# The down projection of the last 256 tokens with tokens as the stationary operand, its weights by rows from a second fp8 copy, and its norm along the rows

## The chip, the cores and the metric

The kernel runs on all 8 cores of one Trainium2 chip. Each core computes one of 8 sequences of 2048 tokens alone; no core waits for another. The metric is the device time of the slowest core, in microseconds (us). TensorE (PE in the profile) multiplies matrices; its weight loads are listed apart (PEld). VectorE is DVE, ScalarE is ACT, GpSimd is POOL, SyncE is SP. POOL and SP also issue the transfers (DMA).

## The reference

Per sequence, with 2048 channels, an inner width of 4096 and a feed-forward width of 6144:

```
x2  = x + layernorm(mixer(layernorm(x)))            # mixer: two projections, a scan over tokens, a projection
g   = silu((ln(x2) @ q(gate_w)) * gate_scale)       # q(.): rounded to fp8
u   =      (ln(x2) @ q(up_w))   * up_scale
f   = ((g * u) @ q(down_w)) * down_scale            # 6144 -> 2048: the down projection
out = x2 + layernorm(f)                             # per token, over its 2048 channels
```

This case is about the last two lines, for the last 256 of the 2048 tokens.

## The kernel before, in words

The tokens are worked in two halves of 1024 (h = 0, 1). Activations lie with channels on the 128 partitions and tokens along the free dimension, so a matmul has a 128x128 tile of weights as its stationary operand and up to 512 tokens as its moving one, and its result has 128 channels by tokens. The stages of each engine's program are written out by hand, in order: B (both input projections, convolution, scan) and C (output projection) of each half, then D(0) (gate and up projections, 48 tiles of 128 of the 6144), E(0) (down projection, 16 output tiles of 128 channels, each over 48 inner tiles), D(1), E(1). Each engine takes its instructions strictly in the order written, and waits on semaphores that the others raise.

The stages around the change:

- **D(1)**: POOL loads one weight tile `wD` (f32 in memory, cast to fp8 on the way: 2 MB read, 512 KB written) for each of 48 steps, into three buffers (L352). A tile may be loaded when the step three before it is done. SP meanwhile stores the first half's results and loads the residual `x2all` of the second half (16 tiles, L469).
- **E(1)** in two passes over the output tiles, `PASS`: first tokens 0 to 767 of the half (16 tiles of 48 x (512+256) columns), then tokens 768 to 1023 (16 tiles of 48 matmuls of 256 columns, L766). Both read the same fp8 copy `wd8` of the down weights, which stage E(0) left in memory: one load `wE` of 768 KB for each tile, three buffers (L374). ACT evicts each tile with its scale (L1006) and squares it (L1017); DVE adds tile and square to `acc_s` and `acc_q` (L1340, L1345).
- The mean and variance per token are sums over channels, so over partitions: TensorE multiplies `acc_s` and `acc_q` with a matrix of ones (L781 to L784 for the first pass, L791 and L792 for the second).
- During the second pass DVE finishes the 16 tiles of the first pass (`final_1`): times `r_b`, minus `mr_b`, plus `x2all` (L1251, L1253, L1255), into one of two buffers `ost_1`; SP stores each (384 KB, L473). A tile waits for the store of the tile two before it. They stand in DVE's program between the sums of the second pass, at most two in a step.
- `last_pass` finishes the second pass: 48 small matmuls with the identity add residual, mean and the scaled tiles (L730, L744, L746), ACT and DVE copy the 16 tiles out (L1027, L1318, L1321), SP stores them (128 KB each, L481).

## Time and profile before

| | us |
|---|---|
| device time, median of 3 runs | 3438.37 (3436.39 to 4074.87) |
| the profiled execution: its own time | 3438.9 |
| its span, slowest core (core 7) | 3437.4 |
| spans of the 8 cores | 3432.7 to 3437.4 |
| PE busy | 3391.4 (99% of the span) |
| DVE busy | 1313.4 (38%) |
| ACT busy | 873.3 (25%) |
| POOL busy | 198.3 (6%) |

The span runs from the first to the last instruction of one core; the execution's own time is 1.5 us longer. Starts in a timeline are us from the span's start. "Releaser" is what ended an engine's idle time. The landing of a transfer is counted from its issue. "PEclk" is the clock that was granted to TensorE, as a share of its full 2.4 GHz.

### The profile page before, as it was taken

What the parts mean: (1) busy time and instruction counts of PE and PEld (TensorE: products, weight loads), DVE (VectorE), ACT (ScalarE), POOL (GpSimd) and SP (SyncE); (2) the same over time, 40 slices, a digit from 0 to 9 for tenths busy, and PEclk for the clock granted to TensorE, in tenths of its full rate; (3) what the DMA queues carried; (4) which work ended last, traced back from release to release, by engine and by line L of the source; (5) the groups of instructions that cost most, each with busy time, mean ns of one, the idle gap of its engine ahead of it and who ended that gap; (6) DMA issues with size and microseconds to landing.
All of it is one profiled execution on the core that took longest, in us unless ns stands there. A gap on an engine that the chain in (4) does not pass through costs nothing.

```text
span 3437.4 us, 40133 instructions; the slowest of 8 cores (3432.7 to 3437.4 us)
## 1 busy us (share of the span) xinstructions
PE 3391.4 (99%) x16492; PEld 1617.8 (47%) x16492; DVE 1313.4 (38%) x1337; ACT 873.3 (25%) x853; POOL 198.3 (6%) x313
## 2 busy tenths in 40 slices
PE   6999999999999999999999999999999999999998
PEld 3444444444444444444444444444444444446667
DVE  4777775537777774042442210111122200001115
ACT  4555552235555521122111100111100000001112
POOL 0111100001111000000000000000000000000000
PEclk9999999999999999999999999999999999999999
DMA  7444449744444595544665456555466744431126
GB/s 162 74 74 74 74 74 193 150 74 74 74 74 74 95 193 89 45 39 38 100 92 59 39 41 88 77 77 67 34 86 101 117 39 40 39 46 56 47 68 197
DMA packets 66565, 279.66 MB, mean 81 GB/s; under 512 B 7888, under 2 KB 10064, under 8 KB 53072
## 3 DMA queue, kind: packets, MB, share of 16 engines
q0 software_dynamic: 34704, 188.78, 44.5%
q1 hardware_dynamic: 31680, 88.32, 8.4%
q8 instruction: 132, 2.16, 0.3%
q14 instruction: 49, 0.40, 0.0%
HBM read 528.74 MB, written 37.75 MB: 165 GB/s over the span
## 4 chain that ended last, share of the span: by engine, by line
PE 97%; DMA 2%; DVE 1%; issue 0%; ACT 0%; SPq 0%; DVEq 0%; ACTq 0%
PE P L494 86%; PE P L766 8%; PE P L501 1%; DMA out<-ost 1%; DMA xt<-xt 1%; PE P L559 1%; PE P L634 0%; PE P L632 0%; DVE ost L1255 0%; DVE ff L1253 0%; DVE ff L1251 0%; DVE cbuf L1124 0%; PE P L618 0%; PE P L615 0%; SPq L391 0%
## 5 line engine op out<-in xcount | busy, mean ns | idle before, releaser
L494 PE MATMUL P<-ln,wB 128*128 128x512 bf16 x3968 | 866.9, 379 | 0.4 <-DVE mr_b L1049 0.4
L494 PE MATMUL P<-ln,wD 128*128 128x512 bf16 x3072 | 663.9, 379 | 0.0
L494 PE MATMUL P<-attn,wD 128*128 128x512 bf16 x3072 | 663.5, 379 | 0.0
L494 PEld LDWEIGHTS P<-ln,wB 128*128 128x128 bf16 x3968 | 388.1, 98 | 469.2 <-issue 1.5
L1246 DVE SCALAR_TENSOR_TENSOR fuse<-P,usc_s,gtmp 128x1024 bf16<-128x1024 f32 x96 | 123.3, 1284 | 1060.9 <-PE P L494 1060.9
L494 PEld LDWEIGHTS P<-ln,wD 128*128 128x128 fp8e4 x3072 | 300.6, 98 | 363.8 <-issue 2.3
L494 PEld LDWEIGHTS P<-attn,wD 128*128 128x128 fp8e4 x3072 | 300.6, 98 | 363.1 <-issue 1.1
L494 PE MATMUL P<-comb,wC 128*128 128x512 bf16 x2048 | 443.3, 379 | 0.8 <-ACT attn L933 0.8
L1124 DVE SCALAR_TENSOR_TENSOR cbuf<-P,chanv_s,cbuf 128x1023 f32<-128x1023 f32 (+2 forms) x192 | 246.1, 1282 | 241.4 <-ACT cbuf L885 227.8
L965 ACT ACTIVATE gtmp<-P,gsc_s 128x1024 bf16<-128x1024 f32 x96 | 107.0, 1115 | 895.3 <-PE P L494 895.3
L766 PE MATMUL P<-fuse,wE 128*128 128x256 bf16 (+1 forms) x2304 | 333.8, 308 | 0.0
L494 PE MATMUL P<-fuse,wE 128*128 128x512 bf16 x1536 | 331.7, 379 | 0.0
L494 PEld LDWEIGHTS P<-comb,wC 128*128 128x128 bf16 x2048 | 200.3, 98 | 243.5 <-issue 2.9
L766 PEld LDWEIGHTS P<-fuse,wE 128*128 128x128 fp8e4 x2304 | 225.4, 98 | 108.3
L494 PEld LDWEIGHTS P<-fuse,wE 128*128 128x128 fp8e4 x1536 | 150.3, 98 | 181.2
L830 ACT ACTIVATE sqb<-attn 128x1024 f32<-128x1024 bf16 x60 | 63.3, 1055 | 267.7 <-DVE attn L1224 152.2
L352 POOL DMA_DIRECT2D wD<-wgu x96 | 50.7, 528 | 1306.1 <-PE P L494 1290.1
L885 ACT ACTIVATE cbuf<-P,chanv_s 128x1024 f32<-128x1024 f32 x64 | 77.0, 1204 | 189.9 <-PE P L494 185.1
L1071 DVE TENSOR_TENSOR acc_q<-acc_q,sqb 128x1024 f32<-128x1024 f32 x90 | 110.2, 1225 | 34.6 <-ACT sqb L830 34.6
L1067 DVE TENSOR_TENSOR acc_s<-acc_s,ff 128x1024 f32<-128x1024 f32 x14 | 17.2, 1226 | 255.9 <-ACT ff L993 255.9
L893 ACT ACTIVATE Xb<-cbuf 128x1024 bf16<-128x1024 f32 x64 | 67.4, 1052 | 144.5 <-DVE cbuf L1132 73.2
L58 ACT ACT_TABLE_LOAD x79 | 101.4, 1283 | 2.5 <-PEq L63 1.1
(121 smaller groups left out, 1630.6 us busy)
## 6 DMA issues: line engine op xcount, KB each, us to landing
wB<-wig POOLq DMA_DIRECT2D x64, 1024.0 KB, 9.9
wD<-wgu POOLq DMA_DIRECT2D x96, 512.0 KB, 10.0
wE<-wd POOLq DMA_DIRECT2D x48, 768.0 KB, 6.3
wC<-wo POOLq DMA_DIRECT2D x32, 1024.0 KB, 11.5
xf<-x SPq DMA_DIRECT2D x32, 512.0 KB, 11.1
wd<-wE SPq DMA_DIRECT2D x16, 768.0 KB, 3.2
xt<-xt SPq DMA_DIRECT2D x8, 1024.0 KB, 17.5
xq<-x SPq DMA_DIRECT2D x16, 512.0 KB, 12.3
```

The source lines that it names most:

```text
L58: return eng.add_instruction(mybir.InstLoadActFuncSet(name=nc.get_next_instruction_name(), act_func_set_id=idx, ins=[], outs=[]))
L352: g.dma_start(wD[n % 3][:, :], wgu_h[i]).then_inc(w_in[n % 3], 16)
L494: mm = t.matmul(ps[:, sub * TS:(sub + 1) * TS], w[:, w0 + k * 128:w0 + (k + 1) * 128], mov[:, k * TH + sub * TS:k * TH + (sub + 1) * TS], ...
L501: return t.matmul(P[pair][:, sub * TS:(sub + 1) * TS], w[:, off + k * 128:off + (k + 1) * 128], ln1[:, k * TH + sub * TS:k * TH + (sub + 1 ...
L766: mm = t.matmul(bank[:, c:e], wE[n % 3][:, k * 128:(k + 1) * 128], fuse[:, k * TH + c0 + c:k * TH + c0 + e], start=(k == 0), stop=(k == NI ...
L830: s.activation(sqb[:, :], src, AF.Square).then_inc(s_sq, 1)
L885: s.activation(tok(cbuf, cc % 2), P[cc % 2][:, :], AF.Identity, bias=cv(5, cc), scale=cv(9, cc)).then_inc(s_tap, 1)
L893: s.activation(tok(Xb, cc % 4), tok(cbuf, cc % 2), AF.Silu).then_inc(s_X, 1)
L965: s.activation(tok(gtmp, i % 2), P[2 * i % 3][:, :], AF.Silu, scale=gsc[:, i:i + 1]).then_inc(s_si, 1)
L1071: v.tensor_add(acc_q[:, :], acc_q[:, :], sqb[:, :]).then_inc(v_aq, 1)
L1124: v.scalar_tensor_tensor(cbuf[:, c0 + sh:c0 + TH], pj[:, 0:TH - sh], cv(6 + k, cc), cbuf[:, c0 + sh:c0 + TH], ALU.mult, ALU.add).then_inc( ...
L1246: v.scalar_tensor_tensor(tok(fuse, i), P[(2 * i + 1) % 3][:, :], usc[:, i:i + 1], tok(gtmp, i % 2), ALU.mult, ALU.mult).then_inc(v_fu, 1)
```

## The change

The first pass of E(1) stays (its sums now stand alone, as `LN_F1`). The second is computed the other way round. A second copy of the down weights, `wdn8`, is made by rows of the inner dimension, in D(1): 48 transfers from memory to memory, each reads 1 MB of f32 and writes 256 KB of fp8, issued by POOL behind each `wD` load. In the last pass the stationary operand is 128 tokens of `fuse` (bf16) and the moving one 512 output channels of `wdn8` (fp8); the result has 128 tokens on the partitions. The weights come in 16 slabs, of three inner tiles each (768 KB, in runs of 2 KB), and all 8 PSUM banks accumulate at once: two groups of 128 tokens by four banks of 512 channels. The first two banks that the first pass still uses are taken last, so slabs 0 to 2 are worked for group 0 first and for group 1 behind the totals.

The norm is then along the free dimension: DVE scales each bank with `dsr` (the down scales on all partitions, a new load of 1 MB) and takes its statistics; ACT makes the inverse deviation of each token and normalizes; DVE adds the residual `x2t`, which SP has loaded with two transposing transfers; SP stores 8 pieces of 256 KB to a second output `outl`, which the host puts in its place. DVE finishes all 16 tiles of the first pass (`final_1`) before it turns to the banks. The identity and its matmuls are gone.

```diff
             def stage_d(h):
@@
                     g.dma_start(wD[n % 3][:, :], wgu_h[i]).then_inc(w_in[n % 3], 16)
+                    if h == 1:
+                        g.dma_start(wdn8_h[i], wdn_h[i]).then_inc(wdn8_out, 16)
@@ stage_e1, POOL
-                    g.dma_start(wE[n % 3][:, :], wd8_h[j % NDC]).then_inc(w_in[n % 3], 16)
+                    if j == NDC:
+                        g.wait_ge(wdn8_out, 16 * NIC)
+                    if j < NDC:
+                        g.dma_start(wE[n % 3][:, :], wd8_h[j]).then_inc(w_in[n % 3], 16)
+                    else:
+                        g.dma_start(bass.AP(wE[n % 3], 0, [[FI, 128], [D, 3], [1, D]]),
+                                    bass.AP(wdn8_h.tensor, (j - NDC) * 3 * 128 * D,
+                                            [[D, 128], [128 * D, 3], [1, D]])
+                                    ).then_inc(w_in[n % 3], 16)
@@ sync_program
+            y.wait_ge(t_u, NH * NIC)
+            for g in range(NGR):
+                c = TH + TA + g * 128
+                y.dma_start_transpose(x2t[:, g * D:(g + 1) * D], x2scr_h[:, c:c + 128]
+                                      ).then_inc(x2t_in[g], 16)
             for d in range(NDC):
+                if d == 1:
+                    y.wait_ge(t_d, 2 * NDC + 4)
+                    y.dma_start(dsr[:, :], bass.AP(dsr_h.tensor, 0, [[0, 128], [1, D]])
+                                ).then_inc(dsr_in, 16)
                 y.wait_ge(v_fin, 3 * (NDC + d + 1))
-                y.dma_start(out_h[d * 128:(d + 1) * 128, TH:TH + 768],
...
+            for g in range(NGR):
+                for b in range(4):
+                    y.wait_ge(v_ol, 4 * g + b + 1)
+                    y.dma_start(outl_h[g * 128:(g + 1) * 128, b * TS:(b + 1) * TS],
+                                lastq(yt, g, b)).then_inc(outl_out, 16)
@@ tensor_program
+            def last_mm(q, g, b):
+                n = ITEM_E[1] + NDC + q
+                for m in range(3):
+                    k = 3 * q + m
+                    c = k * TH + TA + g * 128
+                    mm = t.matmul(last_bank(g, b), fuse[:, c:c + 128],
+                                  wE[n % 3][:, m * D + b * TS:m * D + (b + 1) * TS],
+                                  start=(k == 0), stop=(k == NIC - 1))
+                return mm
+            def stage_e1_last():
+                for q in range(3):
+                    slab(q)
+                    for b in range(4):
...
+                        last_mm(q, 0, b)
+                    if q == 1:
+                        totals_first()
+                t.wait_ge(v_m, 2 * PART[LN_F1] + 1)
+                for q in range(2):
+                    last_mm(q, 1, 0)
+                    last_mm(q, 1, 1)
+                t.wait_ge(v_m, 2 * PART[LN_F1] + 2)
+                for q in range(2):
+                    last_mm(q, 1, 2)
+                    last_mm(q, 1, 3).then_inc(t_d, 1)
+                for b in range(4):
+                    mm = last_mm(2, 1, b)
+                mm.then_inc(t_d, 1)
+                for q in range(3, NDC - 2):
+                    slab(q)
+                    for g in range(NGR):
+                        for b in range(4):
+                            mm = last_mm(q, g, b)
+                    mm.then_inc(t_d, 1)
+                slab(NDC - 2)
+                slab(NDC - 1)
+                for g in range(NGR):
+                    for b in range(4):
+                        last_mm(NDC - 2, g, b)
+                        last_mm(NDC - 1, g, b).then_inc(t_bk, 1)
@@ vector_program
+            def last_stats(g):
+                for b in range(4):
+                    n = 4 * g + b
+                    v.wait_ge(t_bk, n + 1)
+                    v.tensor_mul(lastq(fft, g, b), last_bank(g, b), dsr[:, b * TS:(b + 1) * TS]
+                                 ).then_inc(v_fb, 1)
+                    v.wait_ge(v_fb, n + 1)
+                    v.bn_stats(bstl[:, 24 * g + 6 * b:24 * g + 6 * b + 6], lastq(fft, g, b)
+                               ).then_inc(v_bnl, 1)
...
+            def stage_e1():
...
                 for d in range(NDC):
+                    if d >= 2:
+                        v.wait_ge(out1_out[d % 2], 16 * (d // 2))
+                    final_1(d)
+                v.wait_ge(dsr_in, 16)
+                last_stats(0)
+                last_stats(1)
+                last_residual(0)
+                last_residual(1)
```

How the order moves, at three places. First SP, from the residual's load on (`ost_109` and `ost_107` are `ost_1` before and now). Before:

```order
L469 DMA x2all<-x2scr 128x1024 [waits x2_out1]
L469 DMA x2all<-x2scr 128x1024 x15
L473 DMA out<-ost_109 128x768 [waits v_fin] x16
L481 DMA out<-ost_110 128x256 [waits s_fin] x9
L481 DMA out<-ost_110 128x256 [waits v_fin]
```

Now:

```order
L497 DMA x2all<-x2scr 128x768 [waits x2_out1]
L497 DMA x2all<-x2scr 128x768 x15
L502 DMA_TRANSPOSE x2t<-x2scr 128x2048 [waits t_u]
L502 DMA_TRANSPOSE x2t<-x2scr 128x2048
L510 DMA out<-ost_107 128x768 [waits v_fin]
L507 DMA dsr_s<-dsr 128x2048 [waits t_d]
L510 DMA out<-ost_107 128x768 [waits v_fin] x15
L516 DMA outl<-yt 128x512 [waits v_ol] x8
```

Two transposing loads stand ahead of the first store, and the second store stands behind a wait for TensorE and the load of `dsr`.

Second PE, at the start of the last pass (`P0` to `P3` are the four double banks, `wE0` to `wE2` the weight buffers). Before, one row for each output tile, with the totals behind the first:

```order
L766 MATMUL P2<-fuse_74,wE2_67 128x256 [waits w_in2,s_ff]
L766 MATMUL P2<-fuse_74,wE2_67 128x256 x47
L781 MATMUL P3<-acc_s_93,ones_f_54 128x512 [waits v_as,v_aq,s_ff,v_m]
L782 MATMUL P3<-acc_s_93,ones_f_54 128x256
L783 MATMUL P0<-acc_q_94,ones_f_54 128x512
L784 MATMUL P0<-acc_q_94,ones_f_54 128x256
L766 MATMUL P2<-fuse_74,wE0_65 128x256 [waits w_in0,s_ff]
L766 MATMUL P2<-fuse_74,wE0_65 128x256 x47
```

Now:

```order
L836 MATMUL P2<-acc_q_94,ones_f_54 128x512 [waits v_as,v_aq,v_m]
L837 MATMUL P2<-acc_q_94,ones_f_54 128x256
L838 MATMUL P3<-acc_s_93,ones_f_54 128x512
L839 MATMUL P3<-acc_s_93,ones_f_54 128x256
L785 MATMUL P0<-wE1_66,fuse_74 128x512 [waits w_in1]
L785 MATMUL P0<-wE1_66,fuse_74 128x512 x5
L785 MATMUL P1<-wE1_66,fuse_74 128x512 x6
L785 MATMUL P2<-wE2_67,fuse_74 128x512 [waits v_m]
L785 MATMUL P2<-wE2_67,fuse_74 128x512 x5
L785 MATMUL P2<-wE0_65,fuse_74 128x512 x6
L785 MATMUL P3<-wE2_67,fuse_74 128x512 [waits v_m]
L785 MATMUL P3<-wE2_67,fuse_74 128x512 x5
```

The totals stand behind two slabs of group 0; group 1 of slabs 0 and 1 is worked behind them, in two parts with a wait each.

Third DVE, at the end of its program. Before (L1340 and L1345 are the sums of the second pass):

```order
L1255 TENSOR_TENSOR ost_109<-ff_77,x2all 128x768 [waits v_fin]
L1340 TENSOR_TENSOR acc_s<-acc_s,ff_77 128x256 [waits s_ff,v_as]
L1345 TENSOR_TENSOR acc_q<-acc_q,sqb 128x256 [waits s_sq,v_aq]
L1251 TENSOR_TENSOR ff_77<-ff_77,r_b 128x768 [waits out1_out0]
L1253 TENSOR_TENSOR ff_77<-ff_77,mr_b 128x768 [waits v_fin]
L1255 TENSOR_TENSOR ost_109<-ff_77,x2all 128x768 [waits v_fin]
L1251 TENSOR_TENSOR ff_77<-ff_77,r_b 128x768 [waits out1_out1]
L1253 TENSOR_TENSOR ff_77<-ff_77,mr_b 128x768 [waits v_fin]
L1255 TENSOR_TENSOR ost_109<-ff_77,x2all 128x768 [waits v_fin]
L1340 TENSOR_TENSOR acc_s<-acc_s,ff_77 128x256 [waits s_ff,v_as]
L1345 TENSOR_TENSOR acc_q<-acc_q,sqb 128x256 [waits s_sq,v_aq]
```

Now:

```order
L1305 TENSOR_TENSOR ff_77<-ff_77,r_b 128x768 [waits out1_out0]
L1307 TENSOR_TENSOR ff_77<-ff_77,mr_b 128x768 [waits v_fin]
L1309 TENSOR_TENSOR ost_107<-ff_77,x2all 128x768 [waits v_fin]
L1305 TENSOR_TENSOR ff_77<-ff_77,r_b 128x768 [waits out1_out1]
L1307 TENSOR_TENSOR ff_77<-ff_77,mr_b 128x768 [waits v_fin]
L1309 TENSOR_TENSOR ost_107<-ff_77,x2all 128x768 [waits v_fin]
L1364 TENSOR_TENSOR fft<-P,dsr_s 128x512 [waits dsr_in,t_bk]
L1367 BN_STATS bstl<-fft 128x6 [waits v_fb]
L1364 TENSOR_TENSOR fft<-P,dsr_s 128x512 [waits t_bk]
L1367 BN_STATS bstl<-fft 128x6 [waits v_fb]
```

The sums of the second pass are gone from between the tiles of the first; the banks' instructions all stand behind the last tile (now L1305 to L1309).

## Rows read from the trace of the kernel before

**Rows 1.** The page's head and its granted clock in 40 slices.

```profile
span 3437.4 us, 40133 instructions; the slowest of 8 cores (3432.7 to 3437.4 us)
...
PEclk9999999999999999999999999999999999999999
```

**Rows 2.** Chain of waits, 3368 to 3412 us: start, duration, what.

```profile
by line: DMA out<-ost 66.3%; DVE ost L1255 9.0%; DVE ff L1253 6.5%; DVE ff L1251 6.5%; issue 5.7%; PE P L766 3.3%; ACT ff L1006 1.1%; DVE acc_s L1340 1.0%; DVEq L1252 0.2%; DVEq L1254 0.2%; DVEq L1354 0.2%; SPq L472 0.2%; DVE acc_q L1345 0.
...
3380.76 9.04 DMA out<-ost
...
3389.89 0.57 DVE ff L1251
...
3392.24 9.04 DMA out<-ost
...
3403.73 6.14 DMA out<-ost
```

**Rows 3.** Timeline, 3330 to 3438 us: start, duration, instructions, [idle before, releaser].

```profile
3329.83 5.51 PE L766 MATMUL P<-fuse,wE 128*128 128x256 bf16 x49
...
3337.76 78.76 PE L766 MATMUL P<-fuse,wE 128*128 128x256 bf16 x720
...
3341.96 0.96 DVE L1049 TENSOR_TENSOR mr_b<-P,r_b 128x768 bf16<-128x768 f32 x1 [2.07 <-ACT r_b L812]
...
3419.22 0.96 DVE L1255 TENSOR_TENSOR ost<-ff,x2all 128x768 f32<-128x768 bf16 x1
...
3421.10 1.19 PE L791 MATMUL P<-acc_s,ones_f 128*128 128x256 f32 x2 [4.58 <-DVE acc_q L1345]
```

**Rows 4.** Timeline of the weight loads' issues, 2600 to 2700 us.

```profile
2611.39 0.53 POOL L352 DMA_DIRECT2D wD<-wgu  x1 [13.29 <-PE P L494]
2625.21 0.53 POOL L352 DMA_DIRECT2D wD<-wgu  x1 [13.29 <-PE P L494]
```

**Rows 5.** Tile wE, 3060 to 3437 us: durations ns, and landings.

```profile
L766 PEld LDWEIGHTS P<-fuse,wE x2304: 97/98/98, 3080.1 to 3416.1; 128*128 128x128 fp8e4 x192
...
DMA to landing us min/median/max: 5.0/5.5/9.2
```

**Rows 6.** Stores of line 473: issued 3350 to 3372, 3372 to 3404, 3404 to 3421 us.

```profile
DMA to landing us min/median/max: 4.4/4.7/5.0
...
L473 SPq DMA_DIRECT2D out<-ost x7: 332/332/333, 3373.4 to 3403.7; - x7
...
DMA to landing us min/median/max: 4.9/7.2/9.0
...
DMA to landing us min/median/max: 2.3/3.2/6.1
```

**Rows 7.** Groups by line and shape, DVE: xcount, busy us, mean ns.

```profile
L1087 DVE BATCH_NORM_STATS2 bst<-xt 128x6 f32<-128x512 f32 x32 | 19.7, 678 | 12.5 <-DMA xt<-xt 12.5
...
L1047 DVE TENSOR_TENSOR acc_q<-P,sqb 128x512 f32<-128x512 f32 x6 | 4.1, 681 | 0.0
...
L1090 DVE BATCH_NORM_AGGREGATE mv<-bst 128x2 f32<-128x24 f32 x8 | 2.1, 264 | 0.8
```

**Rows 8.** The same of ACT: the eviction of 128x512.

```profile
L862 ACT ACTIVATE ln<-P 128x512 bf16<-128x512 f32 x16 | 8.6, 589 | 2.1 <-PE P L516 1.9 <-issue 0.2
```

**Rows 9.** Stretches: span, busy of PE, PEld, DVE, ACT, POOL (count), clock, DMA share, GB/s.

```profile
2713.00:2740.00 27.00, 27.00 (x127) 12.26 (x126) 2.57 (x2) 2.23 (x2) 1.05 (x2) 1.00 0.98 198
2770.00:2850.00 80.00, 80.00 (x372) 36.29 (x371) 7.70 (x6) 6.54 (x6) 3.17 (x6) 1.00 0.46 37
3345.00:3400.00 55.00, 55.00 (x507) 49.29 (x505) 27.43 (x48) 8.92 (x20) 5.28 (x10) 1.00 0.80 216
```

**Rows 10.** Tile wD, 2600 to 3070 us: landings of the weight loads.

```profile
DMA to landing us min/median/max: 9.4/9.9/15.1
```

**Rows 11.** Line 481, the last 16 stores of 128 KB: issues and landings.

```profile
L481 SPq DMA_DIRECT2D out<-ost x16: 332/407/1155, 3427.1 to 3435.2; - x16
...
DMA to landing us min/median/max: 1.9/2.1/2.9
```

More of the change, by code:

```diff
@@ L763, in stage_e1 @@
                             t.wait_ge(v_fu, 2 * NIC)
-                        for c in range(0, width, TS):
-                            e = min(c + TS, width)
-                            mm = t.matmul(bank[:, c:e],
+                        for c in range(0, TA, TS):
+                            e = min(c + TS, TA)
+                            mm = t.matmul(P[j % 2][:, c:e],
                                           wE[n % 3][:, k * 128:(k + 1) * 128],
-                                          fuse[:, k * TH + c0 + c:k * TH + c0 + e],
+                                          fuse[:, k * TH + c:k * TH + e],
@@ L780, in totals_pass_0, with totals_first @@
+            def totals_first():
+                t.wait_ge(v_as, NEV * (LN_F1 + 1))
+                t.wait_ge(v_aq, NEV * (LN_F1 + 1))
                 t.wait_ge(v_m, 2 * (PART[LN_F0] + 2))
+                t.matmul(P[2][:, 0:512], ones_f[:, :], acc_q[:, 0:512], start=True, stop=True)
+                t.matmul(P[2][:, 512:TA], ones_f[:, :], acc_q[:, 512:TA], start=True, stop=True)
                 t.matmul(P[3][:, 0:512], ones_f[:, :], acc_s[:, 0:512], start=True, stop=True)
-                t.matmul(P[3][:, 512:768], ones_f[:, :], acc_s[:, 512:768], start=True, stop=True)
@@ L1023, in stage_e1 @@
[L1023 to L1027 removed]
+                            s.wait_ge(v_aq, NEV * LN_F1 + d - 1)
+                        s.activation(first(sqb), ff1(d), AF.Square).then_inc(s_sq, 1)
+                s.wait_ge(t_tot, PART[LN_F1] + 1)
@@ new lines, in final_1 @@
+                final(NDC + d, ff1(d), first(r_b), first(mr_b), first(x2all, d),
+                      ost_1[:, (d % 2) * TA:(d % 2 + 1) * TA])
+            def last_stats(g):
+                for b in range(4):
+                    n = 4 * g + b
[5 more added lines that the diff above has]
+                               ).then_inc(v_bnl, 1)
+                v.wait_ge(v_bnl, 4 * (g + 1))
+                v.bn_aggr(mvl[:, 2 * g:2 * g + 2], bstl[:, 24 * g:24 * g + 24]).then_inc(v_mvl, 1)
+                v.wait_ge(v_mvl, g + 1)
+                v.tensor_scalar_mul(nml[:, g:g + 1], mvl[:, 2 * g:2 * g + 1], -1.0
+                                    ).then_inc(v_nml, 1)
@@ new lines, in last_residual @@
+            def last_residual(g):
+                v.wait_ge(x2t_in[g], 16)
+                for b in range(4):
+                    v.wait_ge(s_yl, 4 * g + b + 1)
+                    v.tensor_add(lastq(yt, g, b), lastq(yt, g, b), lastq(x2t, g, b)
+                                 ).then_inc(v_ol, 1)
+            def stage_e1():
+                for d in range(1, NDC):
+                    n = NEV * LN_F1 + d
+                    v.wait_ge(s_ff, NDC + d + 1)
+                    if d == 1:
+                        v.wait_ge(out_out[0], 16 * 8)
+                        v.tensor_add(first(acc_s), ff1(0), ff1(1)).then_inc(v_as, 1)
+                    else:
+                        v.wait_ge(v_as, n - 1)
+                        v.tensor_add(first(acc_s), first(acc_s), ff1(d)).then_inc(v_as, 1)
+                    v.wait_ge(s_sq, (NEV + 1) * LN_F1 + d + 1)
+                    if d >= 2:
+                        v.wait_ge(v_aq, n - 1)
+                    v.tensor_add(first(acc_q), first(acc_q), first(sqb)).then_inc(v_aq, 1)
+                mean_rstd(PART[LN_F1], P[3][:, 0:TA], P[2][:, 0:TA], first(sqb),
+                          first(acc_q), first(r_b), first(mr_b), s_m, v_m)
+                v.wait_ge(x2all_in, 16 * NDC)
+                for d in range(NDC):
+                    if d >= 2:
+                        v.wait_ge(out1_out[d % 2], 16 * (d // 2))
[5 more added lines that the diff above has]
+                last_residual(1)
@@ L1447 @@
         out[b] = res.results[b]["out"].T
+        out[b, TH + TA:] = res.results[b]["outl"]
     return out
```

238 lines of the change are left out of this document (81 added, 157 removed).

## The prediction

> **What bounds the kernel now.** Start with the page: the span is 3437.4 us at the full clock throughout [rows 1], and TensorE is busy for nearly all of it, so work beside TensorE's costs nothing until it makes TensorE wait, and what counts here is the last pass and what follows it. In the timeline the last pass's 16 tiles run from about 3330.0 us (all but the first of 49 matmuls of 256 columns), with the first tile, then the totals, then 720 matmuls from 3337.76 to 3416.5 [rows 3]. From there to the end 20.9 us pass. The chain of waits shows that this tail isn't only TensorE's: between 3368 and 3412 us the chain does not lie on the matmuls at all, but two thirds of it on the stores `out<-ost`, one of them 9.04 us long, then one finished tile of 2.35 us (3389.89 to 3392.24), then again 9.04 us [rows 2]. DVE finishes the first pass's tiles in step with their stores, the last at 3420.2, its sums are late behind them, and TensorE waits 4.58 us for the sums [rows 3]. So there are two clocks: matmuls, and the pair "finish a tile, store it". The change speeds up what follows the matmuls and leaves the pair as it is.
>
> **Matmuls.** Before, the last pass had 768 matmuls of 256 columns: 78.76 / 720 = 109.4 ns each, 84.0 us. Now 384 of 512 columns. A step of 64 such matmuls takes 13.82 us (the issue of one weight load to the next, 2611.39 to 2625.21 [rows 4]), 216 ns each, so 82.9 us: 1.1 us less. Each still has its own weight load, 98 ns [rows 5], well inside 216. No row shows fp8 as the moving operand; it is bf16 everywhere here. I take the same time; were it half as fast the pass would be 82.9 us longer, were it faster it could not be by more than the weight load allows (98 ns, 45 us less). I stay with the row of the same shape.
>
> **Start of the pass.** Slabs 0 and 1 of group 0 (24 matmuls, 5.2 us) cover the evictions and sums of the first pass as the first tile did; the totals cost the same 2.6 us (3335.2 to 3337.8). Then 12 matmuls (to 3340.4), 12 in banks `P2` (to 3343.0), while the first pass's `mr_b` is finished at 3342.92 [rows 3]: the second wait costs some 0.1 us. New is the wait for slab 3. Its load is issued when slab 0 is done in both groups (3344.3), and 18 matmuls later, at 3348.2, slab 3 is wanted. Loads of this size land after 5.0 to 9.2 us, median 5.5 [rows 5]: a stall of 1.1 to 5.3 us; I take 1.5. Behind it each slab has two slabs' time, 10.4 us. The Trainium skill (DMA: Bandwidth & Descriptors, Anatomy of one DMA) fits a transfer that POOL issues as 2.0 us and its bytes at 436 GB/s; by that estimate a slab would land in 3.8 us and the stall would be none. The last matmul then ends at 3330.0 + 82.9 + 2.6 + 0.1 + 1.5 = 3417.1, half a microsecond later than before.
>
> **The tail, once DVE turns to the banks at time S.** For each bank DVE multiplies (681 ns, `L1047` at 128x512) and takes statistics (678 ns): with the gap 1.41 us, 8 banks 11.3 us; twice an aggregate (264 ns) and a small product, 0.9 us together [rows 7]. Then 8 additions of 512 columns at 0.6 to 0.7 us, start to start, 5.0 us. ACT's four normalizations of a group (589 ns at most each [rows 8]) and its three instructions of one column lie beside the additions of group 0. The last store is 256 KB, between those of 128 KB (2.1 us, 2.9 at most [rows 11]) and of 384 KB without weight loads beside (2.3 to 3.2 [rows 6]): 2.3 us. Sum: S + 19.5 us. Were DVE free in time, S would be when the first bank is ready, 42 matmuls before the end and a pipeline's 0.3 us: 3417.1 - 9.1 + 0.3 = 3408.3.
>
> **But DVE comes late.** Tile 0 is finished 2.35 us behind `mr_b`, at 3345.3, and its store is issued. The second store stands behind SP's wait for slab 3 (done at 3350 + 5.2 = 3355) and the load of `dsr`, 1 MB: at the 198 to 216 GB/s of busy stretches [rows 9] 5 us. So store 1 lands at 3355 + 5 + some 4 = 3364, and only then may tile 3 begin: finished at 3366. From there one tile takes half of (2.35 us of work and its store's landing), since two are under way. The landing is 4.4 to 5.0 us with one store under way, 4.9 to 9.0, median 7.2, with two beside weight loads, and 2.3 to 6.1, median 3.2, when the weight loads stop [rows 6]. Two are always under way now, so (2.35 + 7.2) / 2 = 4.8 us for each tile until the last slab has landed, at about 3408: 8.8 tiles, to tile 11.8; the other 3.2 at (2.35 + 3.2) / 2 = 2.8 us end at 3417. The sums no longer stand between the tiles, but the stores, not DVE, set this pace. S = 3417 rather than 3408.3: 8.7 of the 9.5 us that the shorter tail would give are gone. End: 3436.5.
>
> **New work under cover.** The 48 copies in D(1) read half as much again as the weight loads. These take 0.46 of the DMA's time where nothing else runs [rows 9], so 0.69 with the copies; a load lands after 9.9 us (15.1 at worst, where the residual is loaded [rows 10]) and has 27.6. In the stretch at 0.98 the residual's load is now a quarter smaller. Even 15.1 and a copy's 5 us leave 7. Cost nothing. The two transposing loads are issued near 3080 and wanted near 3429; no row shows one, and nothing of up to 340 us would be seen. SP has nothing else to issue then.
>
> **Sum.** The span becomes 3436.5 - it was 3437.4 - and the execution 3438.0; against the median, which is 0.5 us under the profiled execution, **3437 us**. About 2% (69 us) is what a measurement of this kernel can tell from no change, so this is none. The likeliest case's own range, from the ends of the stores' landings and of the slab's stall, is 3432 to 3442.
>
> **Rivals.**
> *The tiles are finished in time.* If the stores land beside slabs as they do alone, after 3.2 us [rows 6], a tile takes 2.8 us and the 12 behind tile 3 end at 3400, before the first bank. Then S = 3408.3, end 3427.8, time 3429. For it: the slabs' packets are a third of the size, and with one store under way 4.4 us were enough. Against: landings of 7.2 and 9.0 us at a DMA share of 0.80 [rows 6, 9]. It begins to count when a tile takes under 4.1 us. The fit of the Trainium skill named above, taken for SP's transfers too, gives 2.9 us for each store whatever else runs, and so this rival's time.
> *The stores are slower still.* With slabs and stores in flight all the time, each landing 9.0 us, a tile takes 5.7 us: 7.4 tiles to 3408, and at 2.8 to 3.0 us for the others S is 3421 to 3424. End 3441 to 3443, with slabs that come late too up to 3446. It decides from S above 3418.
> *The weights of D(1) come late*, the way to slower by over 2%: if a copy from memory to memory holds the queue, the next `wD` waits. A step has 13.8 us, the load itself takes 0.46 x 13.8 = 6.4; from 7.4 us for a copy on, TensorE waits at each of 48 steps. At 9 us: 48 x 1.6 = 77 us, 3515. Against: a copy has half of a load's bytes to read, so some 3.2 us.
> *The turned matmuls aren't as fast as the others*: at half speed, 3437 + 83 = 3520. The Trainium skill (TensorE: Matmul & The Clock Gate, Weight-path perf modes) says that fp8 runs at the speed of bf16, which no row here shows for the moving operand.
>
> **Chances.** Forecast 0.48, tiles in time 0.22, slower stores 0.23, late weights 0.03, slower matmuls 0.02, something else 0.02. Faster by over 2% would need what none of these gives: 0.01. Of the two rare rivals' 0.05, 0.04 lie over 2% slower, the rest is a lateness of fewer microseconds. Within 2%: 0.95. The range takes in the two rivals beside the forecast, 3429 to 3446.
>
> **What would show it.** In the profile of the changed kernel: 384 matmuls at 216 ns in the last pass; a wait of TensorE for a `wE` load before slab 3, of 1 to 2 us, and none after; stores of the first pass's tiles that land after about 7 us, and a chain that lies on them between 3366 and 3417; the first bank taken by DVE near 3417, with TensorE's last matmul at about the same time, and 19.5 us from there to the end. If DVE waits for TensorE before the first bank, the first rival holds; if DVE takes it after 3418, the second; if TensorE waits in D(1), the third. The forecast is wrong above all if the pace of the stores is not that of the few seen between 3373 and 3404.

## The result, and the profile after

The changed kernel is slower by about a third of a per cent: ratio 1.0034 to the kernel before (95% interval 1.0021 to 1.0046), 3446.5 to 3451.1 us where the kernel before takes 3436.4 to 3438.4, so about 11.7 us. (Of its 8 executions four fell into a state in which some cores get a lower clock, which also happened to the kernel before; they are left out here and below.) Predicted were 3437 us, in a range of 3429 to 3446. The profiled execution took 3448.97 us. Its page begins:

```profile
span 3447.4 us, 38796 instructions; the slowest of 8 cores (3434.4 to 3447.4 us)
...
PE 3367.9 (98%) x15744; PEld 1574.2 (46%) x16056; DVE 1312.9 (38%) x1313; ACT 860.4 (25%) x820; POOL 226.5 (7%) x359
...
wE<-wdn POOLq DMA_DIRECT2D x16, 768.0 KB, 7.7
```

Before, the cores ended within 4.7 us of each other [rows 1]; now they are 13 us apart, though each has the same work. The timeline of core 0, the slowest, from the last pass on (start, duration, instructions, [idle before, releaser]):

```profile
3330.17 5.35 PE L785 MATMUL P<-wE,fuse 128*128 128x512 fp8e4 x24
...
3345.23 0.75 POOL L401 DMA_DIRECT2D wE<-wdn  x1 [13.61 <-PE P L785]
...
3353.10 17.94 PE L785 MATMUL P<-wE,fuse 128*128 128x512 fp8e4 x72 [4.52 <-DMA wE<-wdn]
...
3360.77 0.33 SPq L507 DMA_DIRECT2D dsr_s<-dsr  x1
...
3361.53 15.42 SPq L510 DMA_DIRECT2D out<-ost  x4
...
3371.22 0.56 DVE L1305 TENSOR_TENSOR ff<-ff,r_b 128x768 bf16<-128x768 bf16 x1 [16.05 <-DMA out<-ost]
...
3374.01 6.16 PE L785 MATMUL P<-wE,fuse 128*128 128x512 fp8e4 x20 [2.97 <-DMA wE<-wdn]
...
3394.69 22.61 PE L785 MATMUL P<-wE,fuse 128*128 128x512 fp8e4 x104
3418.60 10.52 PE L785 MATMUL P<-wE,fuse 128*128 128x512 fp8e4 x48 [1.31 <-DMA wE<-wdn]
```

TensorE: 22.61 us for 104 matmuls are 217 ns each, and the pass starts as before [rows 3]. But it waits three times for a slab, and ends at 3429.1. DVE: tile 3 of the first pass (the fourth) starts only at 3371.22, behind the second store, which SP issued at 3361.53. Stores and slabs, from the same core's instructions of line 510 and tile `wE` from 3343 us on:

```profile
L510 SPq DMA_DIRECT2D out<-ost x16: 332/332/2136, 3345.6 to 3426.8; - x16
...
DMA to landing us min/median/max: 2.4/6.9/12.2
```

```profile
L401 POOL DMA_DIRECT2D wE<-wdn x13: 741/752/755, 3345.2 to 3412.7; - x13
...
DMA to landing us min/median/max: 5.8/7.8/12.7
```

The loads of 768 KB landed after 5.5 us before [rows 5]. What follows a stall can be read from the stretches (busy of PE, PEld, DVE, ACT, POOL with counts, granted clock, DMA share, GB/s):

```profile
3353.10:3357.50 4.40, 4.40 (x11) 1.61 (x12) 1.86 (x3) 0.00 (x0) 0.00 (x0) 0.50 0.79 266
3357.50:3365.00 7.50, 7.50 (x36) 3.33 (x34) 0.00 (x0) 0.00 (x0) 0.74 (x1) 0.99 0.20 22
3374.00:3378.00 4.00, 3.99 (x12) 1.47 (x13) 2.07 (x3) 0.00 (x0) 0.00 (x0) 0.59 0.94 263
```

Behind the stall of 4.52 us the granted clock is 0.50, the lower level (1.2 GHz), and 11 matmuls take 4.4 us, where 20 would fit; behind the stall of 2.97 us it is 0.59 for 4 us. At half the clock half of the time is lost: 2.2 us of the 4.4, and 0.41 of 4.0 us with a little behind it, 1.7 us, on top of the waits. So TensorE lost 4.5 + 3.0 + 1.3 us to slabs and 3.9 to the clock, 12.7 together, where 1.5 were forecast.

### The profile page after: what moved, and what is told of

It is laid out like the page before. It is cut to its first block, busy times and chain, and to the rows that moved or that the text cites. A ratio compares the mean times of both kernels' runs of the same rounds, so it can differ in the third digit from the quotient of the medians.

```text
span 3447.4 us, 38796 instructions; the slowest of 8 cores (3434.4 to 3447.4 us)
## 1 busy us (share of the span) xinstructions
PE 3367.9 (98%) x15744; PEld 1574.2 (46%) x16056; DVE 1312.9 (38%) x1313; ACT 860.4 (25%) x820; POOL 226.5 (7%) x359
## 4 chain that ended last, share of the span: by engine, by line
PE 95%; DMA 2%; DVE 1%; issue 1%; ACT 0%; SPq 0%; DVEq 0%; ACTq 0%; POOLq 0%
PE P L529 85%; PE P L773 7%; DMA out<-ost 1%; PE P L536 1%; DMA xt<-xt 1%; PE P L594 1%; PE P L785 1%; DMA wE<-wdn 0%; DVE ost L1309 0%; DVE fft L1364 0%; PE P L669 0%; PE P L667 0%; DVE ff L1305 0%; DVE ff L1307 0%; DVE cbuf L1178 0%
## 5 line engine op out<-in xcount | busy, mean ns | idle before, releaser
L773 PE MATMUL P<-fuse,wE 128*128 128x256 bf16 (+1 forms) x1505 | 248.1, 325 | 1.6
L529 PEld LDWEIGHTS P<-fuse,wE 128*128 128x128 fp8e4 x1536 | 150.3, 98 | 181.2
L773 PEld LDWEIGHTS P<-fuse,wE 128*128 128x128 fp8e4 x1536 | 150.3, 98 | 99.4
## 6 DMA issues: line engine op xcount, KB each, us to landing
wdn<-wdn POOLq DMA_DIRECT2D x48, 256.0 KB, 12.7
```

Of the source, the lines that this page charges most:

```text
L529: mm = t.matmul(ps[:, sub * TS:(sub + 1) * TS], w[:, w0 + k * 128:w0 + (k + 1) * 128], mov[:, k * TH + sub * TS:k * TH + (sub + 1) * TS], ...
L773: mm = t.matmul(P[j % 2][:, c:e], wE[n % 3][:, k * 128:(k + 1) * 128], fuse[:, k * TH + c:k * TH + e], start=(k == 0), stop=(k == NIC - 1))
```

## The experiments

Four things could be behind the 11.7 us: SP's wait ahead of the second store; slabs that come late; the shorter runs (2 KB) in which slabs are read; the copies in D(1). Of the edits only the core is shown. Ratios are to the kernel before, run on the same chip. Where two edited kernels are compared, the difference is that of their medians, and where they ran on different chips also that of their ratios: the kernel before had medians of 3437.3 to 3438.6 us there, so such a difference is good to 1 or 2 us.

**Is it SP's wait for slab 3 and the load of `dsr`?** (`e1_dsr_early`)

```diff
-        dsr = at("dsr_s", COMB + 8192 * NGR, D, F32)
+        dsr = at("dsr_s", LNB + 4096, D, BF16)
@@ stage_e1, POOL, ahead of everything else
+                g.wait_ge(v_fin, 3 * NDC)
+                g.dma_start(dsr[:, :], ...).then_inc(dsr_in, 16)
@@ sync_program
-                if d == 1:
-                    y.wait_ge(t_d, 2 * NDC + 4)
-                    y.dma_start(dsr[:, :], ...).then_inc(dsr_in, 16)
```

> The load of dsr (now bf16, 512 KB, issued by POOL in D(1)) no longer stands before the second store, nor does SP's wait for slab 3. Theory 1 (DVE comes late because the second store is held up to 3361.5 us and lands at 3371): tiles 3 to 15 start some 15 us sooner, DVE takes the first bank when it is ready (TensorE's last matmul less 9 us) and the end is TensorE's last matmul + 12 us, 3441 us of span if TensorE ends at 3429 as now: 6 us less than the changed kernel, some 3 to 4 us over the one before. Rival (TensorE and slabs bind on their own): stores that start sooner meet slabs 3 to 6, slabs land later than 7.8 us, TensorE ends later than 3429 and the end stays at 3445 to 3449.

Ratio 1.0012 (1.0002 to 1.0022), 3442.0 to 3444.3 us: 6 us (medians) to 8 us (ratios) less than the change, as the first theory said. Tile 3 begins at 3358.7 us on core 4, 12.5 us sooner. The waits of the slowest core (line, releaser: us in total, times, longest):

```profile
DVE ff L1304 <- DMA out<-ost: 38.9, 9, 6.6
...
PE P L784 <- DMA wE<-wdn: 8.1, 2, 5.7
...
DVE fft L1363 <- PE P L784: 1.1, 1, 1.1
```

DVE now takes the first bank at 3417.9, 10 us before TensorE ends, and waits once for TensorE behind it. So half of the loss or more hung on what stood ahead of the second store. The edit also takes 1 MB out of the last pass, and this run does not tell SP's order from these bytes. TensorE's 8 us of waiting are still there, 5.7 of them for slab 3.

**Is it the late slabs?** (`e2_four_slabs`) A fourth slab buffer lies where `x2t` was, so slab 3 is loaded in the first pass; `x2t` goes to a part of `fuse` that is done with, and so its two transposing loads are issued between the eighth and ninth store.

```diff
-        x2t = at("x2t", RC + 2 * NDC * TA, NGR * D, BF16)
+        x2t = at("x2t", COMB + 24576, NGR * D, BF16)
+        wX = at("wX", RC + 2 * NDC * TA, FI, FP8)
+        SL = (wE[2], wE[0], wE[1], wX)
@@ sync_program, before store 8
+                if d == 8:
+                    y.wait_ge(t_d, 2 * NDC + 6)
+                    for g in range(NGR):
+                        y.dma_start_transpose(x2t[...], x2scr_h[...]).then_inc(x2t_in[g], 16)
```

> A fourth slab buffer, in the place of x2t; x2t goes where fuse is used up and is loaded behind slab 5. Slab 3 is loaded ahead, each later slab has three slabs' time. Theory 1: TensorE no longer waits for slabs (8.8 us now) and its clock does not fall behind such a wait (some 4 us now), the last matmul ends at 3417; slab 3 is done 5 to 6 us sooner, so are dsr and the second store, but DVE still comes late behind the stores: first bank at 3419 to 3422, end 3440 to 3443, 4 to 7 us less than the changed kernel. Rival (the waits only move): slabs wait elsewhere, because the transfers as a whole are too slow, TensorE ends at 3425 or later and the end stays within 2 us of 3447.

Ratio 1.0038 (1.0024 to 1.0052): no better than the change. On six of eight cores TensorE no longer waited for a slab, on a seventh for 0.8 us, and on these seven its last three matmuls began at 3413.6 to 3416.6, 12 us or more sooner than on the slowest core of the change; the end didn't move, because DVE took the first bank at 3414 to 3421, and at 3431 on core 5, the slowest. The expectation missed (3440 to 3443 us; seven cores ended there or sooner, core 5 at 3451.6). Read alone it would say that the stores set the end. SP's timeline of core 5 shows that the edit brought in something else:

```profile
3355.26 30.61 SPq L518 DMA_DIRECT2D out<-ost  x7
3385.97 20.61 SPq L515 DMA_TRANSPOSE x2t<-x2scr  x2
3406.67 24.83 SPq L518 DMA_DIRECT2D out<-ost  x8
```

Two transposing loads hold SP for 20.6 us, the stores behind them wait, and the throughput of this core falls meanwhile (columns as above); the other seven, where SP is held for 9.0 to 14.1 us, keep 206 to 245 GB/s:

```profile
3370.00:3390.00 20.00, 20.00 (x94) 9.01 (x93) 8.30 (x12) 0.00 (x0) 2.99 (x4) 1.00 0.97 234
3390.00:3410.00 20.00, 15.89 (x64) 6.65 (x63) 4.15 (x6) 0.00 (x0) 1.49 (x2) 0.86 1.14 156
```

So this run says only that freeing TensorE alone is not enough; by how much is mixed with the transposes, and the load of `dsr` still stood ahead of the second store.

**Do stores delay the slabs?** (`e3_no_tile_stores`) The stores of tiles 0 to 13 and DVE's waits for them are left out, so 14 tiles of the output are not written.

```diff
             for d in range(NDC):
+                if d < NDC - 2:
+                    continue
                 y.wait_ge(v_fin, 3 * (NDC + d + 1))
@@ stage_e1, DVE
-                    if d >= 2:
-                        v.wait_ge(out1_out[d % 2], 16 * (d // 2))
                     final_1(d)
```

> Left out: the stores of the first pass's tiles 0 to 13 (384 KB each) and DVE's waits for them; that part of the output is not written. Theory 1 (stores set DVE's time and delay the slabs): the tiles are finished by 3343 + 16 x 2.25 = 3379, the slabs land after 5 to 5.5 us but for slab 3's wait of 1 to 2 us TensorE does not wait, its last matmul ends at 3418, end 3430. Rival A (slabs are late by themselves, for their runs of 2 KB): landings stay at 7 us and over, slab 3's wait stays at 4.5 us, TensorE ends at 3424 to 3426, end 3437.

3436.0 and 3436.7 us. On core 6, the slowest, from tile `wE`:

```profile
  DMA wE<-wdn: 3.2, 2
...
DMA to landing us min/median/max: 4.8/5.2/7.6
```

Without stores beside them the same slabs land after 5.2 us instead of 7.8, TensorE waits 3.2 us instead of 8.8, and the time falls by 12 to 13 us. (The medians of the eight cores are 5.1 to 6.1 us, and 7.2 to 8.4 in the change.) The stores are what delays the slabs, though DVE waits for no store here either, so the 12 us are both effects together. Even so one stall stays at slab 3: 2.9 us on this core, 1.8 to 2.9 on all.

**Is it the shorter runs of the slabs?** (`e4_slab_6k`) The slabs are read from the other copy, in runs of 6 KB, so the last pass multiplies with other values.

```diff
-                        g.dma_start(bass.AP(wE[n % 3], 0, [[FI, 128], [D, 3], [1, D]]),
-                                    bass.AP(wdn8_h.tensor, ...)).then_inc(w_in[n % 3], 16)
+                        g.dma_start(wE[n % 3][:, :], wd8_h[j - NDC]).then_inc(w_in[n % 3], 16)
```

> The slabs are read from the other fp8 copy in its own layout, 6 KB in one run for each partition as before the change; same bytes, the last 256 tokens come out of other weights. Theory 1 (what delays slabs is the company of stores and dsr): landings stay at 7 to 8 us, slab 3's wait 3 to 4.5 us, end within 3 us of the changed kernel. Rival A (the runs of 2 KB): landings go back to 5.0 to 5.5 us (6.3 beside stores), slab 3's wait to 1.5 us, end 4 to 6 us less.

Ratio 1.0026 (1.0014 to 1.0038), 3447.1 to 3449.1 us; the slabs of the slowest core landed after 7.0 us (median; 7.8 with runs of 2 KB). The medians of the two kernels differ by 1.5 us and their ratios by 2.8, and the intervals overlap: at most some 3 us of the 11.7 could be this, and perhaps nothing.

**Both remedies** (`e5_four_dsr`: the edits of the first and the second run together)

> Both remedies at once: four slab buffers, and the load of dsr (bf16) in D(1), so that SP's second store stands behind nothing. Theory 1 (two losses, one on TensorE by late slabs, one on DVE by late stores, and each alone hides the other's gain): TensorE's last matmul starts near 3415 as with four slabs alone, tile 3 begins near 3358 as with dsr early alone, the stores' pace of 4.4 us gives S = 3358 + 12 x 4.4 + 1 = 3412, the end 3432 to 3434, so 6 to 9 us less than with dsr early alone, and 3 to 6 less than the kernel before. Theory 2 (the stores' pace gets slower by as much as the slabs come sooner, since all share one memory): S stays near 3418 and the time near 3440. Theory 3 (it is the tail behind S that grew): S falls to 3412 and the end stays.

Ratio 1.0021 (1.0011 to 1.0031), 3440.9 to 3450.6 us, no better than `dsr` early alone. The expectation missed: it had 6 to 9 us less. The transposing loads are the reason I give: on core 7, the slowest of the profiled execution (which is the fastest of the eight), they hold SP for 14.4 us,

```profile
3347.21 31.27 SPq L517 DMA_DIRECT2D out<-ost  x8
3378.57 14.41 SPq L514 DMA_TRANSPOSE x2t<-x2scr  x2
3393.08 25.39 SPq L517 DMA_DIRECT2D out<-ost  x8
```

and DVE's longest wait for a store, 15.6 us, falls there. `e9_spare` tests it.

**More buffers for the finished tiles** (`e6_all3`: seven, with both remedies; `e7_ring`: seven, with `dsr` early and three slab buffers)

```diff
-        out1_out = sems("out1_out", 2)
+        out1_out = sems("out1_out", 7)
+        ost_3 = at("ost_3", COMB, 5 * 768, F32)
@@ stage_e1, DVE
-                    if d >= 2:
-                        v.wait_ge(out1_out[d % 2], 16 * (d // 2))
+                    if d == 2:
+                        v.wait_ge(t_d, 2 * NDC + 3)
+                    if d >= 7:
+                        v.wait_ge(out1_out[d % 7], 16 * (d // 7))
```

> As the run with four slab buffers and dsr early, and seven instead of two buffers for the finished tiles, so that DVE may run seven tiles ahead of the stores. Theory 1 (the wait of DVE for the two buffers sets S): tiles take 2.35 us each as long as buffers are free, 16 are done before 3407, DVE waits for TensorE ahead of the first bank, S = 3407 to 3409, the end is 13 to 14 us behind the last matmul's 3416, so 3428 to 3431, and the time 3430 to 3433, 6 to 8 us less than before. Theory 2 (the memory's throughput sets it): the stores pile up, slabs come later again by some us, the last matmul is at 3422 or later and the time near 3437.

(The new buffers lie in the part of `fuse` that slabs 0 to 2 have used up, so DVE waits for TensorE ahead of tile 2.) Ratio 1.0023 (1.0013 to 1.0032), 3442.3 to 3449.4 us; the first theory missed. DVE ran ahead until 3370 and the stores piled up; on core 4, the slowest:

```profile
3350.00:3370.00 20.00, 19.55 (x92) 8.73 (x90) 18.12 (x28) 0.00 (x0) 2.99 (x4) 1.00 1.02 294
3370.00:3390.00 20.00, 16.89 (x79) 7.49 (x78) 7.79 (x12) 0.00 (x0) 2.99 (x4) 1.00 1.18 171
3390.00:3410.00 20.00, 8.15 (x27) 3.02 (x26) 0.00 (x0) 0.00 (x0) 0.74 (x1) 0.69 1.11 199
```

The DMA's share rises to 1.18 and its throughput falls from 294 to 171 GB/s; two slabs took 29.9 and 31.7 us to land, and TensorE waited 11.9 us for the second. From 3365.8 us on the transposing loads are in flight as well, and the next run, which has the seven buffers without them, shows no such fall.

> dsr early and seven buffers for the finished tiles, but three slab buffers. Theory 1 (with dsr early TensorE's waits for slabs set the end, not DVE): DVE's waits for stores shrink from about 35 us to under 15, S stays at 9 us ahead of TensorE's end, TensorE waits 4 to 8 us as with dsr early alone, and the time is 3440 to 3443. Theory 2 (stores still set S): the time falls to 3433 or less.

Ratio 1.0018 (1.0008 to 1.0027), 3442.6 to 3445.2 us: as its first theory said, but up to 2 us above its range. On core 0, the slowest, DVE waits for no store, but 41 us for TensorE, and TensorE 9.7 us for slabs:

```profile
DVE fft L1372 <- PE P L790: 41.2, 1, 41.2
...
PE P L790 <- DMA wE<-wdn: 9.7, 4, 6.1
```

Here the transposing loads are issued in D(1). The stretch in which the throughput fell to 171 GB/s above is now:

```profile
3370.00:3390.00 20.00, 16.66 (x70) 6.92 (x68) 9.34 (x14) 0.00 (x0) 2.23 (x3) 0.91 0.96 287
```

All eight cores move 276 to 294 GB/s in it; with the transposing loads beside seven buffers they moved 92 to 208. So the pile of stores alone does not bring the fall, and the transposing loads beside two buffers brought it on one core only (core 5 above). Where both meet, all cores fall; why is not shown. DVE's wait for buffers can be bought off entirely, and with three slab buffers it is worth nothing.

**Do the copies in D(1) cost anything?** (`e8_no_copies`) They are left out, and the slabs read the other copy in the same runs of 2 KB, so the last pass multiplies with other values.

```diff
-                    if h == 1:
-                        g.dma_start(wdn8_h[i], wdn_h[i]).then_inc(wdn8_out, 16)
@@
-                                    bass.AP(wdn8_h.tensor, ...
+                                    bass.AP(wd8_h.tensor, ...
```

> The 48 copies in D(1) are left out, and the slabs read the other copy of the weights in the same runs of 2 KB, so the values in the last pass are not the reference's. The prediction's step (copies cost nothing): the time is that of the changed kernel, 3446 to 3449, and the time at which the last pass begins is the same within 0.5 us. Rival (the copies delay TensorE a little in each step without a wait that the trace names, or leave the memory slower): the last pass begins sooner and the time falls by 2 us or more.

Ratio 1.0036 (1.0021 to 1.0050), 3447.9 to 3451.0 us. The last pass begins at 3328.0 to 3331.0 us on its eight cores, and at 3327.7 to 3331.4 with the copies. So no delay by the copies is seen; the 2 us of the rival would stand out.

**The transposing loads out of the last pass** (`e9_spare`) `x2all` needs 768 of 1024 columns of each tile; packed, it leaves 8 KB per partition, and `x2t` lies there, loaded in D(1) as in the change.

```diff
-        x2all = at("x2all", RA, NDC * TH, BF16)
+        x2all = at("x2all", RA, NDC * TA, BF16)
-        x2t = at("x2t", COMB + 24576, NGR * D, BF16)
+        x2t = at("x2t", RA + 2 * NDC * TA, NGR * D, BF16)
```

> As the run with four slab buffers and dsr early, but the transposed residual lies in the 8 KB per partition that x2all leaves free when its tiles are packed, so its 1 MB is loaded in D(1) and no longer in the last pass. Theory 1 (the last pass is bound by what the memory has to move: about 9.4 MB of slabs and 6.3 MB of stores from 3345 to 3408 at some 235 to 250 GB/s): 1 MB less is 4 us less, S falls from 3412 to 3418 to 3408 to 3414, the slowest core ends near 3434 and the time is 3434 to 3438, 3 to 6 us below the run before it and equal to or 1 to 3 us below the kernel before. Theory 2 (only the order of the stores behind each other counts, not the bytes beside): S and the time stay within 1.5 us of the run with four slabs and dsr early.

Ratio 0.9998 (0.9988 to 1.0008), 3435.1 to 3439.0 us: 6 us (medians) to 8 us (ratios) less than with the transposing loads in the last pass, at or above the upper end of the 3 to 6 expected, and the spread of the executions falls from 10 to 4 us. DVE's longest wait for a store is 6.5 us on core 1, the slowest, and TensorE waits 0.7. That SP was held counts for more than the bytes is my reading, not shown: both went together. So `dsr` early, a fourth slab buffer and this place for `x2t` win back all of the 11.7 us. The run also prices the late slabs cleanly: from `e1_dsr_early`, which has `x2t` in D(1) too, it differs by the fourth slab buffer (and the places of `x2all` and `x2t`), and it takes 5 us less. Of the 11.7 us, then, 6 to 8 are what stood ahead of the second store and 5 the slabs that come late to three buffers.

**A third buffer for the finished tiles** (`e10_spare_ring3`: with the edits of the run before)

> The same with three instead of two buffers for the finished tiles. Theory 1 (the memory's throughput is the bound; more stores in flight only lengthen each landing): stores land after 7 to 9 us instead of 5 to 6, S is within 2 us of the run with two buffers, slabs land later by 1 to 3 us, TensorE waits up to 3 us, and the time is the same within 2 us. Theory 2 (the two buffers are the bound): three in flight at the same landing give a tile in 2.9 instead of 4.4 us, S becomes TensorE's (3407), and the time falls by 4 us or more.

Eight of nine executions took 3432.0 to 3433.1 us, one 3467.3, which leaves the interval at 0.9973 to 1.0022; against 3437.5 of the kernel before, as the medians go, it is 4.5 us less. On core 0, the slowest:

```profile
DVE ff L1317 <- DMA out<-ost: 18.9, 9, 5.0
...
DVE fft L1376 <- PE P L796: 7.7, 1, 7.7
```

TensorE waits for no slab; DVE has finished its tiles 7.7 us before the first bank is ready, and takes it at 3407.6. So the second theory held: three in flight, landing after 7.8 us (median), were not slowed as much as their number rose. The first pass's stores and the slabs fit beside each other if four slabs and three tiles may be in flight. Seven tiles gained nothing in either run above, but four slab buffers with seven tiles ran only beside the transposing loads, so that seven are too many is not shown.

**The first group's residual added by POOL** (`e11_spare_pool` with two, `e12_r3_pool` with three buffers)

```diff
@@ POOL, behind the last slab
+                for b in range(4):
+                    g.wait_ge(s_yl, b + 1)
+                    g.tensor_add(lastq(yt, 0, b), lastq(yt, 0, b), lastq(x2t, 0, b)
+                                 ).then_inc(g_ol, 1)
@@ stage_e1, DVE
-                last_residual(0)
                 last_residual(1)
```

> As the run with the residual in the spare 8 KB, and POOL instead of DVE adds the residual of the first group of 128 tokens, beside DVE's statistics of the second group. The eight additions take DVE 4.9 us behind the last statistics; four of them leave it, so the end comes 2.4 us sooner if POOL is done before that (it has the 6 us of the second group's statistics, 1.5 us for each addition). If POOL takes 2 us or more for one, or slows DVE's instructions by sharing its path to memory (statistics longer than 0.69 us), the gain shrinks to under 1 us or turns round. Expected time 2 us below the run with the residual in the spare 8 KB, 3432 to 3436.

> The run with three buffers for the finished tiles, with POOL adding the first group's residual. Theory 1 (behind S the end is set by DVE's chain of instructions and then by the last stores, 22.9 us with three buffers, where the eight stores of 256 KB are issued within 4.5 us, and 20.1 us with POOL, where four of them go out 3 us earlier): S stays at 3407 to 3408, the end is 3427.5 to 3428.5 and the time 3429 to 3430.5, 2 to 3.5 us below the run with three buffers and 8 us below the kernel before. Theory 2 (all eight cores end within 4 us of each other and share the memory, so the stores of the end cannot land sooner): the end stays at 3430 and the time at 3432 to 3433.

With two buffers the time is 1.5 us less than without POOL (medians; 3435.2 to 3437.9 us), ratio 0.9995 (0.9985 to 1.0005). With three, some 3 us less: 3429.9 to 3431.2 us, ratio 0.9977 (0.9966 to 0.9988), so this version beats the changed kernel by about 19 us and the kernel before by about 8. Its core 1, behind the first group's statistics:

```profile
3415.49 4.48 POOL L426 TENSOR_TENSOR yt<-yt,x2t 128x512 f32<-128x512 f32 x4 [18.68 <-ACT yt L1098]
3415.70 0.69 DVE L1385 BATCH_NORM_STATS2 bstl<-fft 128x6 f32<-128x512 bf16 x1
...
3416.71 8.11 SPq L534 DMA_DIRECT2D outl<-yt  x8
...
3421.61 2.81 DVE L1397 TENSOR_TENSOR yt<-yt,x2t 128x512 f32<-128x512 f32 x4 [1.82 <-ACT yt L1098]
```

POOL takes 1.12 us for each addition, and DVE's statistics beside it still take 0.69. The end lay 21.9 us behind the first bank, not 20.1 as expected: the last of the eight stores land after up to 4.4 us.

## Why the prediction was wrong

**Matmuls.** Right: 216 ns each, with fp8 as the moving operand. **The copies and transposing loads in D(1).** Right: nothing. The DMA's share was 0.65 from 2770 to 2850 us, 0.69 forecast. A copy landed after 12.6 us (median), where 5 had been reckoned, and a `wD` load after 10.4, 17.5 at worst; it has 27.6. The transposing loads, at 3080 us, held SP for 3.3 and 5.0 us, where it had nothing else to issue. **The second wait ahead of banks `P2`, the totals.** As forecast.

**The wait for slab 3.** This is the step that failed first, as a term that was mis-sized. 1.5 us were taken between bounds of 1.1 and 5.3, and it was 4.52: the load landed after 7.73 us, not 5.5, and it was issued at 3345.2, 0.9 us later than reckoned, while the slab was wanted only 0.4 us later. I had taken the median of the loads of the whole of E(1) [rows 5], of which 19 of 31 were issued before the last pass's stores. The same view of the kernel before, from 3340 to 3437 us, has the 12 loads beside stores:

```profile
DMA to landing us min/median/max: 5.2/6.4/9.2
```

That median would have made it 2.5 us. And the changed kernel packs more together: three slabs (issued at 3345.2, 3346.5 and 3349.1) and store 0 (3345.6) start within 4 us. Without the stores a load takes 5.2 us (`e3_no_tile_stores`) and the wait is 2.9. The Trainium skill (DMA: Bandwidth & Descriptors, Anatomy of one DMA) would have a load of this size land in 3.8 us as an estimate, by 2.0 us and its bytes at 436 GB/s; the medians shown here, 5.2 to 7.8, are well above it, and the measured ones decide.

**The price of a stall.** It was counted as its own length, and the clock behind it at nothing. The rows show the clock at its lower level there: 2.2 us more for the stall of 4.5 us and 1.7 for that of 3.0.

**"Behind it each slab has two slabs' time."** 10.4 us, yes, but loads landed after up to 12.7 us, and two more waits of 3.0 and 1.3 us came, where none had been forecast. Together with the two above: the last matmul ends at 3429.1, not 3417.1 (11.2 of these 12.0 us are the waits and the clock above the 1.5 forecast, 0.2 the later start; 0.6 is spread over the pass and not explained).

**The second store.** The chain of causes was right, its times were late with slab 3: the load of `dsr` was issued at 3360.8 (3355 forecast), store 1 landed 9.6 us after its issue at 3371.1 (3364), tile 3 was finished at 3373.5 (3366). Of these 7.5 us 3.0 are the wait for slab 3, 2.2 the clock behind it and some 2 the load of `dsr` and the store that follow it. `e1_dsr_early` shows what standing behind them costs: 6 to 8 us of the time.

**The pace of the tiles.** Right: from tile 3 to tile 15, finished at 3426.6, 12 tiles in 53.1 us, 4.4 us each, where 51 us had been forecast. While slabs were loaded it was 4.7 us each (tile 12 at 3415.8), 4.8 forecast; but the loads went on 10 us longer than the forecast had them, so that only the last tiles were without them. So S was 3426.6 and not 3417, by 7.5 us at the start of the tiles and 2.1 in their pace. The chain of waits of core 0 from 3335 to 3430 us again lies above all on the stores, as in [rows 2] (where the prediction says that it does not touch the matmuls at all, it overlooks 3.3%, 1.5 us):

```profile
by line: DMA out<-ost 50.6%; PE P L785 15.6%; DMA wE<-wdn 8.1%; DVE ost L1309 6.2%; issue 5.2%; DVE ff L1305 4.2%; DVE ff L1307 4.2%; DVE fft L1364 2.2%; PE P L836 0.9%; PE P L838 0.9%; PE P L837 0.5%; PE P L839 0.5%; SPq L507 0.3%; DVEq L1
...
3345.23 7.73 DMA wE<-wdn
...
3353.10 7.59 PE P L785 x24
3360.77 0.33 SPq L507
...
3361.53 9.60 DMA out<-ost
```

**The tail.** 20.8 us instead of 19.5: its terms for DVE held (8 banks at 1.39 us, 8 additions in 4.91), the last store landed 3.3 us behind the last addition, not 2.3.

**The rivals.** The second (stores still slower, S above 3418) is the one that came, but not by its mechanism. It wanted landings of 9.0 us for each store and 5.7 us for each tile (and by its own terms S would be 3421 to 3422, not 3424); the landings had a median of 6.9 us, 7.2 forecast, and the tiles started late. The prediction did name two clocks, matmuls and stores, but it did not have the stores delay the slabs (7.8 us, and 5.2 without stores), nor that with one of the two mended the other still sets the end (`e1_dsr_early`, `e2_four_slabs`). The range was too narrow as well: the stall's own bound of 5.3 us, carried through to S by the chain that the text itself described, would have reached 3441 without any rival, and near 3443 with the clock.

## What to carry to other kernels

When a change turns one late load into what a queue waits for, price it with loads that run beside the same traffic, add the matmuls at half clock behind the stall, and follow it through to everything issued behind that wait. Transfers that no step needs soon (`dsr`, transposing loads) belong into a stretch where the DMA is idle, on a queue where nothing stands behind them. If two engines are fed by one memory, remedy both before judging either, and give each just the buffers that keep it busy: a third buffer for stores gained 4.7 us beside four slab buffers, seven beside three slab buffers gained nothing.

## What the runs showed of the hardware that I had not expected

- **Transposing loads.** Two of 512 KB each land after 7.1 and 8.7 us where the DMA is little used, and hold the issuing engine for 3.3 and 5.0 us, the second longer than the first; beside slabs and stores the two together held it for 9.0 to 20.6 us on the eight cores of `e2_four_slabs`, and up to 32.1 us in `e6_all3`, where they landed after up to 33.0 us. On core 5 of `e2_four_slabs` the throughput fell meanwhile to 156 GB/s at a DMA share of 1.14, and on all cores of `e6_all3`, where up to seven stores may be in flight too, to 92 to 208 GB/s; with the seven stores and no transposing load (`e7_ring`) the same stretch moved 276 to 294. The Trainium skill (DMA: Bandwidth & Descriptors, Latency and other measured facts) gives a DMA transpose with a non-contiguous middle dimension an effective 261 GB/s, which for 512 KB would be 2.0 us as an estimate; no landing here, 7.1 us and more, was near it.
- **The clock behind a stall.** After 4.5 us without a matmul 11 matmuls ran at the lower level, in 4.4 us; a stall of 1.3 us left no trace in the granted clock (1.00 in the stretch behind). Between the two the length alone does not decide: behind a stall of 2.0 us the clock was 0.50 from 3352 to 3354 us (`e3_no_tile_stores`, core 1), and behind one of 3.4 us it was 1.00 (`e8_no_copies`, core 4, from 3413.6 to 3420 us). What does is open.
- **What a core gets from the memory.** The best stretches of 20 us moved 294 to 316 GB/s on one core with all eight active. The Trainium skill (HBM Reference, Specifications) says that two cores share one stack, some 358 GB/s for each when both stream. No stretch of 20 us read here went above that; single slices of 2.7 us did, up to 384 GB/s on core 0 of the changed kernel. Whether the 13 us between equal cores in the changed kernel come from a neighbour's traffic was not tested: it stays open.
- **The last stores.** Eight of 256 KB landed after 2.4 to 3.0 us on core 0 of the changed kernel, whose cores end 13 us apart, and after 3.5 to 5.1 us on core 0 with three buffers, where all cores end within 4 us. That they share the memory would explain it, but it is not shown, and other cores speak less clearly: on core 6 of the changed kernel the median was 4.3 us too.
